# Last pair of tiles: both gates projected ahead of both ups, its looks and first list taken ahead of the FFN, its second prune inside the break

## The chip, the core and the metric

The kernel runs on one core of one Trainium2 chip. The metric is the device time of one execution in microseconds (us), the median of several runs. A core has engines with queues of their own that run side by side and wait for each other only through semaphores: TensorE (PE in the profile) for matmuls and transposes, VectorE (DVE), ScalarE (ACT), GpSimd (POOL), and SyncE (SP), which issues DMAs. PSUM has eight banks of 512 float32 per partition; matmuls write there and the other engines read it.

## The reference

1024 tokens of width H = 512 pass through four layers, each added to its input after a layer norm: a pruned gated MLP, an FFN with 4-bit weights, attention, and the same FFN again. The change is about the first two.

```python
def _L0_attn_a_ref(x, w_gate, w_up, w_down):      # I = 1376
    s = silu(einsum('bsh,ih->bsi', x, w_gate))
    k = int(0.5 * I)
    _, idx = top_k(-abs(s), k)                    # the k smallest of each row ...
    s = s with s[row, idx] = 0.0                  # ... are set to zero
    s = s * einsum('bsh,ih->bsi', x, w_up)
    return einsum('bsi,hi->bsh', s, w_down)

x = x + _L0_attn_a_ref(_layernorm(x), w_gate, w_up, w_down)
x = x + _L0_ffn_ref(_layernorm(x), ...)           # (silu(x @ gate) * (x @ up)) @ down, I = 1792
x = x + _L0_attn_b_ref(_layernorm(x), ...)
x = x + _L0_ffn_ref(_layernorm(x), ...)
```

## The kernel before, in words

All queues are written out by hand: what stands in an engine's program is done in that order. Matmul operands are split in a high and a low float16 part, so a product is three matmuls (`mm3`, lines 1458 to 1460).

**The pruned MLP.** The tokens are 8 tiles of 128, handled as 4 pairs (n = 0 to 3, tiles t = 2n and 2n+1). Per tile PE projects gate (`project(ga, ...)`) and up (`project(ua, ...)`): 36 matmuls into three banks each, at bank 0 or at bank 3. ACT's `gate(t)` applies silu to the gate (L712) and takes the absolute value and its row sum (L717; semaphore `ga_abs`). DVE's `product(t)` multiplies gate and up into `prod` (L1083; semaphore `ua_used`, which also says that the bank of the up is free).

**The cut of a pair.** The threshold of each row is found by six looks. `start(n)` (L962) makes a first guess for both tiles from the row sums; one look is `count(n, it)` on ACT (two passes, L680, one per tile, of 1376 elements) and `step(n, it)` on DVE (L968, L971), which moves the guess. After five steps and the sixth count DVE takes, for each tile, `mask` (L980: the values not above the guess) and `largest` (L984: the eight largest of them, the "list"), then `finish`, `verify_rows` and `verify` once for the pair, and `prune(t)` (L1073) once per tile.

**Down projection.** `turn` on PE transposes the pruned `prod` of a tile in three groups (L1467), ACT and DVE take each group out of PSUM as high and low part (`fill_h`, L664 and L933), and `pair_down` multiplies by the down weights. DVE adds the result to `x` (`down_added`, L1126). The down projection of pair n-1 stands on PE behind the projections of pair n: the three groups of its first tile are turned into banks 0 to 2 inside the last projection (`turns`, after three quarters of it), the rest is `pair_down(n-1, ...)`.

**The FFN's first chunk.** Each FFN runs in two chunks of 512 tokens. A chunk has 14 blocks (FB); per block PE computes gate and up in four groups each (L1607), ACT evicts the first group of either (L769), applies silu (L774) and makes the high part (L778), DVE adds the other six groups (L1216, L1227) and multiplies (`ffn_product`, L1233), POOL makes the low part (L552), and PE multiplies the result by the down weights (L1636, L1639). Chunk 0 needs tiles 0 to 3 only, so it starts while the last pair (tiles 6 and 7) isn't finished. The rest of that pair's selection is laid between the blocks by `last_pair(n)` on DVE and on ACT; after block 9 (`BREAK`) PE turns and projects down the last pair, which is called the break here. The layer norm of tiles 0 to 3 (`ln_stats`, `ln_rstd`, `ln_normed`, `ln_low`) is computed in the MLP's last pair.

Order on PE for the last pair before: gate 6, up 6, gate 7, up 7 (with `turns`), `pair_down(2, ...)` with the transposes of the FFN's input in it (`turn_rows`, L1556), then the FFN. The waits at these places: the gate of a tile waits for the silu of the tile ahead (bank 0), the up for `ua_used` of the tile ahead (bank 3).

## Time and profile before

| | us |
|---|---|
| median of 3 runs | 833.32 (831.39 to 833.72) |
| the profiled execution, its own time | 833.63 |
| its span (first to last instruction) | 831.8 |
| PE busy | 788.7 (95%) |
| DVE busy | 678.6 (82%) |
| ACT busy | 435.7 (52%) |
| POOL busy | 439.6 (53%) |

A row of a timeline gives the start, the duration, engine and line, and in brackets how long the engine had been idle before it and what ended that. Instructions overlap a little in the records: a 128x512 matmul is drawn 0.38 us long and starts 0.22 us after the one ahead. Times in the text are from the span's start.

### The profile page before, as it was taken

The page shows a single profiled execution, that of the slowest core. Times are in us where ns is not written, and L with a number is a line of the kernel's source. Part 1 is how long each engine was busy: PE and PEld are TensorE (multiplying, and loading weights), DVE is VectorE, ACT ScalarE, POOL GpSimd, SP SyncE. Part 2 cuts the span into 40 slices and gives each one's busy share as a digit, 9 for nine tenths or more (in the row PEclk, how much of TensorE's full clock was granted, in tenths as well). Part 3 has the DMA queues.
Part 4 walks back from the last instruction along what each step waited for, and adds up shares of the span by engine and source line. Part 5 has one row for each costly group of instructions (what it writes and reads, how often), then busy time and mean ns, then how long its engine had stood idle before and what let it go on. Part 6 is the DMA issues. An engine that isn't in the chain of part 4 may idle for free.

```text
span 831.8 us, 11788 instructions
## 1 busy us (share of the span) xinstructions
PE 788.7 (95%) x4073; PEld 329.4 (40%) x4073; DVE 678.6 (82%) x1173; ACT 435.7 (52%) x600; POOL 439.6 (53%) x636
## 2 busy tenths in 40 slices
PE   8998999998899999999999999999999999999995
PEld 4554454553344334445433212221223344444442
DVE  7786746769995979998857799999968898878884
ACT  6786547394332353343314488887864544454441
POOL 0397776986670648857574948946311321132121
PEclk9999999999999999999999999999999999999999
DMA  9756553441120430000170103214222000000001
GB/s 365 235 153 154 166 149 94 108 119 44 57 59 17 147 119 0 1 1 1 40 113 2 36 17 65 62 32 78 27 26 26 0 1 1 1 23 29 1 1 51
DMA packets 49177, 54.54 MB, mean 66 GB/s; under 512 B 11660, under 2 KB 40444, under 8 KB 49116
## 3 DMA queue, kind: packets, MB, share of 16 engines
q1 hardware_dynamic: 42076, 47.86, 21.4%
q0 software_dynamic: 7040, 5.92, 3.6%
q8 instruction: 32, 0.52, 0.3%
q14 instruction: 29, 0.24, 0.1%
HBM read 41.02 MB, written 2.10 MB: 52 GB/s over the span
## 4 chain that ended last, share of the span: by engine, by line
PE 57%; DVE 25%; issue 6%; ACT 4%; POOL 3%; DMA 2%; SPq 0%; DVEq 0%; ACTq 0%
PE ps L1607 14%; DVE work L1361 13%; PE ps L1458 8%; PE ps L1460 8%; PE ps L1459 8%; PE ps L1636 7%; PE ps L1639 4%; DVE wa L1216 3%; PE ps L1783 3%; DMA x<-in_x 2%; DVE wa L1227 2%; PE ps L1756 2%; ACT work L680 1%; PE ps L1467 1%; POOL wa L579 1%
## 5 line engine op out<-in xcount | busy, mean ns | idle before, releaser
L1607 PE MATMUL ps<-work,wf 128*128 128x512 f16 x896 | 231.0, 380 | 14.4 <-DVE wa L1227 7.3
L552 POOL TENSOR_TENSOR work<-work 128x512 f16<-128x512 f32 x56 | 64.8, 1158 | 195.7 <-ACT work L778 195.7
L1361 DVE TENSOR_REDUCE work<-ps 128x1 f16<-128x512 f32 x256 | 158.3, 683 | 11.2 <-PE ps L1756 11.2
L850 ACT ACTIVATE wa<-ps 128x1024 f32<-128x1024 f32 x128 | 125.8, 1027 | 44.8 <-PE ps L1769 44.6
L1227 DVE SCALAR_TENSOR_TENSOR wa<-ps,work,wa 128x512 f32<-128x512 f32 x168 | 125.3, 746 | 17.2 <-PE ps L1607 11.3
L1216 DVE SCALAR_TENSOR_TENSOR wa<-ps,work,wa 128x512 f32<-128x512 f32 x168 | 125.2, 745 | 13.9 <-ACT wa L769 9.7
L1607 PEld LDWEIGHTS ps<-work,wf 128*128 128x128 f16 x896 | 83.2, 98 | 131.4 <-DVE wa L1227 15.3
L1636 PE MATMUL ps<-wf,work 128*128 128x512 f16 x416 | 123.8, 379 | 1.5 <-POOL work L552 1.5
L769 ACT ACTIVATE wa<-ps,work 128x512 f32<-128x512 f32 x112 | 76.1, 679 | 92.0 <-PE ps L1607 91.9
L1458 PE MATMUL ps<-wa,work 128*128 128x512 f16 (+1 forms) x328 | 120.6, 368 | 1.8 <-DVE work L1349 0.7
L1459 PE MATMUL ps<-wa,work 128*128 128x512 f16 (+1 forms) x328 | 120.3, 367 | 0.0
L1460 PE MATMUL ps<-wa,work 128*128 128x512 f16 (+1 forms) x328 | 120.3, 367 | 0.0
L774 ACT ACTIVATE work<-wa 128x512 f32<-128x512 f32 x56 | 35.3, 630 | 77.4 <-DVE wa L1216 77.4
L1756 PE MATMUL ps<-work 48*128 48x512 f16 x224 | 68.1, 384 | 6.5 <-DVE work L1361 3.9
L680 ACT ACTIVATE work<-work,cur 128x1376 f16<-128x1376 f32 x48 | 68.8, 1435 | 6.5 <-DVE cur L971 3.8
L1639 PE MATMUL ps<-wf,work 128*128 128x512 f16 x208 | 70.4, 379 | 0.0
L525 POOL TENSOR_TENSOR work<-work 128x256 int32<-128x256 int32 x56 | 45.7, 816 | 42.5 <-DMA work<-in_gate_w 35.6
L1636 PEld LDWEIGHTS ps<-wf,work 128*128 128x128 f16 x416 | 40.3, 98 | 50.8 <-POOL work L552 4.0
L1769 PE MATMUL ps<-work 49*128 49x512 f16 x224 | 57.8, 381 | 1.5 <-ACT wa L850 1.5
L778 ACT ACTIVATE work<-work 128x512 f16<-128x512 f32 x56 | 35.3, 630 | 43.4 <-DVE work L1233 41.9
L1756 PEld LDWEIGHTS ps<-work 48*128 48x128 f16 x224 | 16.6, 93 | 89.3 <-DVE work L1361 82.8
L1458 PEld LDWEIGHTS ps<-wa,work 128*128 128x128 f16 x328 | 32.2, 98 | 37.1 <-DVE work L1349 2.2
(152 smaller groups left out, 1147.8 us busy)
## 6 DMA issues: line engine op xcount, KB each, us to landing
work<-in_gate_z SPq DMA_DIRECT2D x28, 128.0 KB, 2.9
work<-in_gate_w SPq DMA_DIRECT2D x28, 128.0 KB, 3.0
work<-in_up_z SPq DMA_DIRECT2D x28, 128.0 KB, 2.9
work<-in_up_w SPq DMA_DIRECT2D x28, 128.0 KB, 3.2
work<-in_down_z SPq DMA_DIRECT2D x28, 128.0 KB, 3.1
work<-in_down_w SPq DMA_DIRECT2D x28, 128.0 KB, 2.3
work<-in_down_s SPq DMA_DIRECT2D x28, 128.0 KB, 2.9
work<-in_qkvw SPq DMA_DIRECT2D x1, 3072.0 KB, 13.3
```

The lines of the kernel that those rows point to most:

```text
L680: act.activation(scratch16[:, j, :], v_abs[n % 2][:, j, :], ACT.Sign, scale=-1.0, bias=cur[:, j:j + 1], accum_out=signs[:, j:j + 1]).then_ ...
L850: act.activation(probs[kb % PB][:, t % 2, :, :], ps[:, 3 + t % 2 * 2:5 + t % 2 * 2, :], ACT.Exp, scale=HD ** -0.5).then_inc(exp_done, 1)
L1216: dve.scalar_tensor_tensor(gate_sum[n % 2], ps[:, (6, 5, 7)[g - 1], :], gate_scale(g, n), gate_sum[n % 2], ALU.mult, ALU.add).then_inc(dve ...
L1227: dve.scalar_tensor_tensor(up_sum[n % 2], ps[:, (6, 5, 7)[g - 1], :], up_scale(g, n), up_sum[n % 2], ALU.mult, ALU.add).then_inc(dve_evict ...
L1361: dve.tensor_reduce(maxima[:, p % 2, at:at + 1], ps[:, r % 3, :], AX, ALU.max).then_inc(max_done, 1)
L1458: pe.matmul(dst, st[0], mv[0], start=first, stop=False)
L1459: pe.matmul(dst, st[0], mv[1], start=False, stop=False)
L1460: return pe.matmul(dst, st[1], mv[0], start=False, stop=last)
L1607: mm = pe.matmul(ps[:, bank, :], w[:, g, ib * P:(ib + 1) * P], x_in[part][:, g, :], start=part == 0, stop=part == 1)
L1636: pe.matmul(ps[:, j, :], h_t[ib % 2][0][:, j * P:(j + 1) * P], fd[part][:, ib, :], start=ib == 0 and part == 0, stop=False)
L1639: pe.matmul(ps[:, i, :], h_t[ib % 2][1][:, i * P:(i + 1) * P], fd[0][:, ib, :], start=False, stop=False)
L1756: pe.matmul(ps[:, r % 3, :], stack_of(0, slot, 1)[rows, 0, qt * P:(qt + 1) * P], stack_of(1, slot, 1)[rows, 0, :], start=True, stop=True). ...
```

## The change

It touches the last pair (tiles 6 and 7) only.

- PE: gate 6 (bank 0), gate 7 (bank 3), up 6 (bank 0), up 7 (bank 3, with `turns`). Up 6 waits for the silu of tile 6, up 7 for that of tile 7. `turns`, which writes banks 0 to 2, waits for `ua_used` of tile 6 as well.
- ACT: silu and absolute value of both gates, three counts, the three fills of tile 4, a count, a fill, a count, two fills; the sixth count stands behind `norm`, ahead of the FFN's first block.
- DVE: the layer norm's statistics, `start`, step 0, product 6, steps 1 and 2, the three fills of tile 4, product 7, step 3, then fills, `ln_normed` and step 4, and the mask and list of tile 6 (into the space of the MLP's transposed input, `early_masked`) ahead of `ln_low`.
- Between the FFN's blocks DVE has: mask of tile 7 behind block 0, its list behind block 1, `finish` and `verify_rows` behind 3, `verify` behind 5, the prune of tile 6 behind 7. The prune of tile 7 stands in the break behind the first three fills. ACT has no count there.

```diff
@@ scalar @@
             def gate(t):
                 n, j = t // 2, t % 2
-                bank = 3 if t == 1 else 0
+                bank = 3 if t in (1, TILES - 1) else 0
...
+            count(PAIRS - 2, LOOKS - 1)
+            for t in range(TILES - 2, TILES):
+                gate(t)
+            for it in range(3):
+                count(PAIRS - 1, it)
+            for g in range(GB):
+                fill_h(g, g)
+            count(PAIRS - 1, 3)
+            fill_h(0, 0)
+            count(PAIRS - 1, 4)
+            fill_h(1, 1)
+            fill_h(2, 2)
...
             norm(0, x_t[0])
-            count(PAIRS - 1, LOOKS - 2)
+            count(PAIRS - 1, LOOKS - 1)
 
             def last_pair(n):
-                if n < 2:
-                    count(PAIRS - 1, LOOKS - 1, (n,))
@@ vector @@
+            last = PAIRS - 1
+            dve.wait_ge(da_added, CH)
+            ln_stats(sel, 0, range(CH))
+            ln_rstd(sel, 0, CH)
+            start(last)
+            step(last, 0)
+            product(TILES - 2)
+            step(last, 1)
+            step(last, 2)
+            for g in range(GB):
+                fill_h(g, g)
+            product(TILES - 1)
+            step(last, 3)
+            fill_h(0, 0)
+            ln_normed(0, range(CH))
+            step(last, 4)
+            fill_h(1, 1)
+            down_added(TILES - 4, TR)
+            fill_h(2, 2)
+            mask(last, 0, early_masked)
+            largest(0, early_masked)
+            ln_low(0, x_t)
+            down_added(TILES - 3, DO)
...
             def last_pair(n):
+                if n == 0:
+                    mask(last, 1)
                 if n == 1:
-                    mask(last, 0)
-                if n == 2:
-                    largest(0)
+                    largest(1)
                 if n == 3:
-                    mask(last, 1)
-                if n == 4:
-                    largest(1)
-                if n == 5:
                     finish(last)
                     verify_rows()
-                if n == 6:
+                if n == 5:
                     verify(last)
                 if n == 7:
                     prune(TILES - 2)
-                if n == 8:
-                    prune(TILES - 1)
                 if n == BREAK:
                     for g in range(GB):
                         fill_h(g, (4, 6, 5)[g])
+                    prune(TILES - 1)
@@ tensor @@
                     if hb == 2:
                         pe.wait_ge(ga_silu, t + 2)
+                        if n + 1 == PAIRS:
+                            pe.wait_ge(ua_used, t + 1)
...
+                if n + 1 == PAIRS:
+                    pe.wait_ge(tr_lo, x_fill(t) + 1)
+                    pe.wait_ge(ga_silu, t)
+                    project(ga, 0, t).then_inc(ga_full, 1)
+                    pe.wait_ge(tr_lo, x_fill(t + 1) + 1)
+                    pe.wait_ge(ua_used, t)
+                    project(ga, 3, t + 1).then_inc(ga_full, 1)
+                    pe.wait_ge(ga_silu, t + 1)
+                    project(ua, 0, t).then_inc(ua_full, 1)
+                    pe.wait_ge(ga_silu, t + 2)
+                    project(ua, 3, t + 1, turns).then_inc(ua_full, 1)
```

How the queues read at three places. First ACT, from the silu of tile 7 (`gate`, L712 before and L714 after); L664/L666 are the fills, L680/L682 the counts. Before:

```order
L712 ACTIVATE work<-ps 128x1376 [waits da_full,ga_full]
L717 ACTIVATE work,sums<-work 128x1376 [waits pruned,ga_silu]
L664 ACTIVATE work<-ps 128x512 [waits tr_full] x2
L664 ACTIVATE work<-ps 128x384 [waits tr_full]
L680 ACTIVATE work,signs<-work,cur 128x1376 [waits cut_ready]
L680 ACTIVATE work,signs<-work,cur 128x1376
```

The same place after:

```order
L714 ACTIVATE work<-ps 128x1376 [waits da_full,ga_full]
L719 ACTIVATE work,sums<-work 128x1376 [waits pruned,ga_silu]
L682 ACTIVATE work,signs<-work,cur 128x1376 [waits cut_ready]
L682 ACTIVATE work,signs<-work,cur 128x1376
L682 ACTIVATE work,signs<-work,cur 128x1376 [waits cut_ready]
L682 ACTIVATE work,signs<-work,cur 128x1376
L682 ACTIVATE work,signs<-work,cur 128x1376 [waits cut_ready]
L682 ACTIVATE work,signs<-work,cur 128x1376
L666 ACTIVATE work<-ps 128x512 [waits tr_full] x2
L666 ACTIVATE work<-ps 128x384 [waits tr_full]
```

Three counts of two passes have moved ahead of the three fills of tile 4. Next DVE, from `start` of the last pair (L962/L972); L968 and L971 (L978, L981) are a step, L933/L943 a fill, L1083/L1093 a product, L1111 `ln_normed`. Before:

```order
L962 TENSOR_SCALAR cur<-sums 128x2 [waits ga_abs,sel_step]
L933 TENSOR_TENSOR work<-ps,work 128x512 [waits tr_hi] x2
L933 TENSOR_TENSOR work<-ps,work 128x384 [waits tr_hi]
L1083 SCALAR_TENSOR_TENSOR work<-ps,work 128x1376 [waits ga_abs,ua_full]
L968 SCALAR_TENSOR_TENSOR frac<-signs,sums 128x2 [waits cut_ready,cut_counted]
L971 SCALAR_TENSOR_TENSOR cur<-frac,cur 128x2 [waits sel_step]
L1111 TENSOR_SCALAR work<-x,mean_var,rstd 128x512 x4
```

After:

```order
L972 TENSOR_SCALAR cur<-sums 128x2 [waits ga_abs,sel_step]
L978 SCALAR_TENSOR_TENSOR frac<-signs,sums 128x2 [waits cut_ready,cut_counted]
L981 SCALAR_TENSOR_TENSOR cur<-frac,cur 128x2 [waits sel_step]
L1093 SCALAR_TENSOR_TENSOR work<-ps,work 128x1376 [waits ga_abs,ua_full]
L978 SCALAR_TENSOR_TENSOR frac<-signs,sums 128x2 [waits cut_ready,cut_counted]
L981 SCALAR_TENSOR_TENSOR cur<-frac,cur 128x2 [waits sel_step]
L978 SCALAR_TENSOR_TENSOR frac<-signs,sums 128x2 [waits cut_ready,cut_counted]
L981 SCALAR_TENSOR_TENSOR cur<-frac,cur 128x2 [waits sel_step]
L943 TENSOR_TENSOR work<-ps,work 128x512 [waits tr_hi] x2
L943 TENSOR_TENSOR work<-ps,work 128x384 [waits tr_hi]
```

Product 6 now stands behind step 0, and the fills behind step 2. Last PE, where `turns` begins inside the last up projection. Before:

```order
L1458 MATMUL ps<-wa,work 128x352
L1459 MATMUL ps<-wa,work 128x352
L1460 MATMUL ps<-wa,work 128x352
L1467 MATMUL ps<-ident,work 128x128 [waits pruned,ga_silu]
L1467 MATMUL ps<-ident,work 128x128 x10
L1458 MATMUL ps<-wa,work 128x512
```

After:

```order
L1476 MATMUL ps<-wa,work 128x352
L1477 MATMUL ps<-wa,work 128x352
L1478 MATMUL ps<-wa,work 128x352
L1485 MATMUL ps<-ident,work 128x128 [waits pruned,ua_used,ga_silu]
L1485 MATMUL ps<-ident,work 128x128 x10
L1476 MATMUL ps<-wa,work 128x512
```

The first transpose has one more wait, for the product of tile 6.

## Rows read from the trace of the kernel before

**Rows 1.** Busy by stretch (PE, PEld, DVE, ACT, POOL, clock, DMA share, GB/s)

```profile
144.00:182.50 38.50, 38.50 (x210) 20.93 (x209) 27.84 (x69) 23.64 (x35) 34.52 (x56) 1.00 0.45 113
```

**Rows 2.** Timeline of DVE, from product 6 to the last pair's start

```profile
152.02 1.58 DVE L1083 SCALAR_TENSOR_TENSOR work<-ps,work 128x1376 f32<-128x1376 f32 x1
153.52 2.46 DVE L1089 BATCH_NORM_STATS2 stats<-x 128x6 f32<-128x512 f32 x4
...
160.35 0.17 DVE L962 TENSOR_SCALAR cur<-sums 128x2 f32<-128x2 f32 x1
```

**Rows 3.** Timeline of ACT, from the silu of tile 7 to the second look

```profile
157.32 1.32 ACT L712 ACTIVATE work<-ps 128x1376 f32<-128x1376 f32 x1 [11.15 <-PE ps L1460]
...
159.93 0.19 ACT L717 ACTIVATION_READ_ACCUMULATOR work<-work 128x1 f32 x1
162.99 1.47 ACT L664 ACTIVATE work<-ps 128x512 f16<-128x512 f32 x3 [2.87 <-PE ps L1467]
164.33 1.45 ACT L680 ACTIVATE work<-work,cur 128x1376 f16<-128x1376 f32 x1
...
167.09 0.20 ACT L680 ACTIVATION_READ_ACCUMULATOR work<-work,cur 128x1 f32 x1
167.83 1.44 ACT L680 ACTIVATE work<-work,cur 128x1376 f16<-128x1376 f32 x1 [0.54 <-DVE cur L971]
```

**Rows 4.** Timeline of DVE, the fills of tile 4 and product 7

```profile
163.62 1.75 DVE L933 TENSOR_TENSOR work<-ps,work 128x512 f16<-128x512 f32 x3 [3.09 <-ACT work L664]
165.50 1.59 DVE L1083 SCALAR_TENSOR_TENSOR work<-ps,work 128x1376 f32<-128x1376 f32 x1
```

**Rows 5.** Timeline of PE: up 7, its turns, pair_down, the FFN's first block

```profile
157.12 0.38 PE L1458 MATMUL ps<-wa,work 128*128 128x512 f16 x1
...
162.35 1.36 PE L1467 MATMUL ps<-ident,work 128*128 128x128 f32 x11
...
165.29 0.38 PE L1458 MATMUL ps<-wa,work 128*128 128x512 f16 x1
...
182.49 1.98 PE L1607 MATMUL ps<-work,wf 128*128 128x512 f16 x8
```

**Rows 6.** PE's longest stall of the MLP, in the timeline

```profile
70.03 2.26 PE L1467 MATMUL ps<-ident,work 128*128 128x128 f32 x11 [2.81 <-DVE work L1073]
```

**Rows 7.** Busy by stretch, behind that stall (columns as in group 1)

```profile
70.30:73.60 3.30, 3.30 (x15) 2.33 (x14) 3.30 (x5) 2.46 (x4) 3.12 (x5) 0.51 0.42 112
```

**Rows 8.** Timeline of ACT, high parts of blocks 0, 1, 2, 7 and 8 of chunk 0

```profile
190.58 0.63 ACT L778 ACTIVATE work<-work 128x512 f16<-128x512 f32 x1 [0.96 <-DVE work L1233]
197.53 0.63 ACT L778 ACTIVATE work<-work 128x512 f16<-128x512 f32 x1 [2.37 <-DVE work L1233]
203.91 0.63 ACT L778 ACTIVATE work<-work 128x512 f16<-128x512 f32 x1 [1.54 <-DVE work L1233]
...
238.43 0.63 ACT L778 ACTIVATE work<-work 128x512 f16<-128x512 f32 x1 [2.06 <-DVE work L1233]
245.33 0.63 ACT L778 ACTIVATE work<-work 128x512 f16<-128x512 f32 x1 [2.14 <-DVE work L1233]
```

**Rows 9.** Timeline of PE in chunk 1: the same group three blocks apart

```profile
355.00 1.03 PE L1607 MATMUL ps<-work,wf 128*128 128x512 f16 x4
...
373.12 1.03 PE L1607 MATMUL ps<-work,wf 128*128 128x512 f16 x4
```

**Rows 10.** Timeline of DVE in the FFN's first blocks

```profile
183.48 0.67 DVE L971 SCALAR_TENSOR_TENSOR cur<-frac,cur 128x2 f32<-128x2 f32 x1
...
188.34 0.75 DVE L1216 SCALAR_TENSOR_TENSOR wa<-ps,work,wa 128x512 f32<-128x512 f32 x1 [0.69 <-ACT wa L769]
...
192.44 2.14 DVE L980 SCALAR_TENSOR_TENSOR work<-work,cur 128x1376 f32<-128x1376 f32 x1
```

**Rows 11.** Timeline of DVE in the break: fills 2 and 3

```profile
249.17 1.16 DVE L933 TENSOR_TENSOR work<-ps,work 128x512 f16<-128x512 f32 x2 [1.25 <-ACT work L664]
```

**Rows 12.** Timeline of PE in the break: the first turn of tile 7

```profile
251.26 0.60 PE L1467 MATMUL ps<-ident,work 128*128 128x128 f32 x4
```

More of the change, by code:

```diff
@@ L183, in hybrid_layers @@
         xn_a = work[:, at:at + H]
+        early_masked = work[:, at - HB * 2 * P:at - HB * 2 * P + IA]
+        assert at - HB * 2 * P + IA <= FREE
         assert at + H <= FREE
@@ L737, in _ @@
                 .then_inc(scales_ready, 1)
-            for n in range(1, PAIRS):
+            for n in range(1, PAIRS - 1):
                 t = 2 * n
@@ L744, in _ @@
                     count(0, LOOKS - 1)
-                if n + 1 < PAIRS:
-                    fill_x(t + 2)
+                fill_x(t + 2)
                 gate(t + 1)
@@ L750, in _ @@
                 count(n, 0)
-                if n + 1 < PAIRS:
-                    fill_x(t + 3)
+                fill_x(t + 3)
                 for g in range(GB):
@@ L755, in _ @@
                     fill_h(g, g)
-                if n + 1 < PAIRS:
-                    count(n, 4)
+                count(n, 4)
+            count(PAIRS - 2, LOOKS - 1)
[10 more added lines that the diff above has]
+            fill_h(2, 2)
             def norm(i, high, places=range(CH)):
@@ L974, in _, with mask @@
             GOAL = K_ZERO + 3.5
-            def mask(n, j):
+            def mask(n, j, into=masked):
                 if j == 0:
@@ L979, in mask, with largest @@
                 v = v_abs[n % 2][:, j, :]
-                sel.did(dve.scalar_tensor_tensor(masked, v, cur[:, j:j + 1], v, ALU.is_le, ALU.mult))
+                sel.did(dve.scalar_tensor_tensor(into, v, cur[:, j:j + 1], v, ALU.is_le, ALU.mult))
                 sel.settle()
-            def largest(j):
-                sel.did(dve.max(top8[:, j, :], masked))
+            def largest(j, of=masked):
+                sel.did(dve.max(top8[:, j, :], of))
                 sel.settle()
@@ L1081, in product @@
                 dve.wait_ge(ga_abs, t + 1)
-                bank = 0 if t == 0 else 3
+                bank = 0 if t in (0, TILES - 2) else 3
                 dve.scalar_tensor_tensor(p, psf[:, bank * 512:bank * 512 + IA], HS / WS, p, ALU.mult, ALU.mult)\
@@ L1177, in _ @@
                 prune(t - 1)
-                if n > 1:
+                if n == 1 or n + 1 == PAIRS:
+                    pass
+                else:
                     product(t)
-                    if n + 1 < PAIRS:
-                        fill_x(t + 2)
-                        normed(t + 3)
+                    fill_x(t + 2)
+                    normed(t + 3)
                 if n + 1 == PAIRS:
-                    dve.wait_ge(da_added, CH)
-                    ln_stats(sel, 0, range(CH))
-                    ln_rstd(sel, 0, CH)
+                    break
                 start(n)
@@ L1191, in _ @@
                 step(n, 0)
-                if n + 1 < PAIRS:
-                    fill_x(t + 3)
-                else:
-                    ln_normed(0, range(CH))
+                fill_x(t + 3)
                 for g in range(GB):
@@ L1199, in _ @@
                     if g == GB - 2:
-                        down_added(t - 2, DO if n + 1 < PAIRS else TR)
-                if n + 1 < PAIRS:
-                    step(n, 4)
-                    down_added(t - 1, TR)
-                else:
-                    ln_low(0, x_t)
-                    down_added(t - 1, DO)
-                    step(n, LOOKS - 2)
+                        down_added(t - 2, DO)
+                step(n, 4)
+                down_added(t - 1, TR)
+            last = PAIRS - 1
[21 more added lines that the diff above has]
+            down_added(TILES - 3, DO)
             def add_gate(d0, n, g):
@@ L1273, in ffn_chunk @@
                 ffn_blocks(CHUNKS * FB * f + FB * c, D_CHUNK * (CHUNKS * f + c), between)
-            last = PAIRS - 1
             def last_pair(n):
+                if n == 0:
+                    mask(last, 1)
                 if n == 1:
-                    mask(last, 0)
-                if n == 2:
-                    largest(0)
+                    largest(1)
                 if n == 3:
-                    mask(last, 1)
-                if n == 4:
-                    largest(1)
-                if n == 5:
                     finish(last)
                     verify_rows()
-                if n == 6:
+                if n == 5:
                     verify(last)
@@ L1570, in turns @@
                             turn(n - 1, 0, g, g)
-                for j in range(2):
+                for j in range(2 if n + 1 < PAIRS else 0):
                     pe.wait_ge(tr_lo, x_fill(t + j) + 1)
@@ L1582, in _ @@
                         project(ua, 3, t + 1, turns).then_inc(ua_full, 1)
[L1583 to L1586 removed]
+                    if n >= 2:
+                        pe.wait_ge(da_added, t - 2)
+                    normed(t + 2 + j)
+                if n + 1 == PAIRS:
[9 more added lines that the diff above has]
+                    project(ua, 3, t + 1, turns).then_inc(ua_full, 1)
                 if n == 1:
```

4 lines of the change are left out of this document (removed).

## The prediction

> **What bounds the kernel now.** I read the busy shares by stretch first. From 144.00 to 182.50, the last pair and its layer norm, PE is busy 38.50 of 38.50 us [rows 1]: every look, fill and product of ACT and DVE there is hidden behind matmuls, and nothing can be won, only lost, by moving them. Next the chunk's rhythm. Blocks of chunk 1 that carry no selection work come every (373.12 - 355.00) / 3 = 6.04 us [rows 9]. In chunk 0 the eight steps from the high part of block 0 to that of block 8 take 245.33 - 190.58 = 54.75 us [rows 8], 6.43 more than 8 x 6.04: here DVE, with masks, lists and prunes between its additions, sets the pace. So the change takes work from where DVE bounds and puts it where PE bounds. The question is whether ACT and DVE have the room there in time. That is read from the timelines of the two engines ahead of the first look.
>
> **What it takes out of the FFN.** A block behind which a mask stands takes 197.53 - 190.58 = 6.95, so the mask costs 0.91; a list 203.91 - 197.53 = 6.38, costs 0.34; a prune 245.33 - 238.43 = 6.90, costs 0.86 [rows 8, 9]. Out of the steps between blocks 0 and 8 go both masks (1.82), one list (0.34) and one prune (0.86): 3.02 us. `finish` and `verify` only change places. The last step of the looks no longer stands just ahead of DVE's first addition (0.67 us for its second instruction [rows 10]), of which ACT's first eviction would hide most: -0.2, between 0 and -0.5.
>
> **What it puts back into the FFN.** The mask of tile 7 now stands behind block 0, where DVE sat idle 0.69 us until ACT had evicted [rows 10]. It lasts 2.14 as the mask two blocks on does; 2.14 - 0.69 = 1.45 us late. I take +1.4 (from 0, if the start has more slack than this idle time, to 2.1). The prune of tile 7 stands in the break behind fills that end at 249.17 + 1.16 = 250.33 [rows 11]; PE wants to turn that tile at 251.26 [rows 12]. A pass over 1376 elements takes 1.58 us [rows 2] to 2.14 [rows 10]: done at 251.9 to 252.5, plus 0.1 for the signal. PE stalls 0.7 to 1.3; I take +0.9. All the fills and matmuls behind it shift with it. FFN in all: -3.0 - 0.2 + 1.4 + 0.9 = **-0.9 us**.
>
> **What it does ahead of the FFN.** PE first. All four projections are equally long: 165.29 - 157.12 less 1.20 for the turns = 6.97 us [rows 5], so gate 7 ends one projection earlier, near 150.15, and up 7 still runs from 157.12 and reaches its turns at 162.35. The new bank waits ahead of them cost nothing: silu 7, which begins 6.97 earlier than now, near 150.35, and takes 1.32 [rows 3], is done 5 us before up 7 wants its bank, and silu 6 as long before up 6. The row sums of tile 7 stand near 159.93 + 0.19 - 6.97 = 153.15.
>
> But DVE does not come to `start` then. It is in an unbroken chain up to 152.02, then had product 6 (1.50 to the next start) and the layer norm's statistics and roots from 153.52 to 160.35 [rows 2]. Product 6 moves behind step 0; the norm stays ahead of `start`. So `start` moves from 160.35 to 158.85 only: the gate that is ready 7 us earlier buys 1.5 us.
>
> From there the chain of looks runs between two engines: a count of two passes lasts 167.29 - 164.33 = 2.96, and from its end to the next count 0.54 goes by for the step [rows 3]. `start` is done at 159.02, count 0 runs 159.06 to 162.02, step 0 ends at 162.5, product 6 takes 1.59 [rows 4] from 162.6: done near **164.2**. PE has stood at its turns since 162.35 and needs banks 0 to 2: a stall of 1.9 us that isn't there now. The turns (1.20) and the last quarter (1.74) then end at 167.2.
>
> The fills of tile 4 stand behind three looks on both engines. Counts 1 and 2 run 162.54 to 165.50 and 166.04 to 169.0. The ACT fill starts at 169.0; DVE's first fill starts 163.62 - 162.99 = 0.63 later and takes 0.6 (a third of 1.75) [rows 3, 4]: `pair_down` can start at **170.3**, where it starts at 165.29 now. A second stall of 3.1 us. Together 5.0 us, whatever happens to the first, since the second end follows from the looks, not from PE.
>
> Is something later still? I laid the rest out with the same durations. Product 7 171.5 to 173.1, step 3 at 174.0, `ln_normed` done near 177.7, when PE, after the 33 matmuls (0.22 each) and 11 transposes (1.20) of a tile, wants to turn those rows at 170.3 + 8.4 = 178.7: 1 us of room. Fills 2 and 3 of tile 5 near 178.8 and 180.1, wanted at 183 and 185.6. Mask and list of tile 6 until 183.8, `ln_low` until 186.3; the FFN wants it at 170.3 + (182.49 - 165.29) = 187.5 [rows 5]. The sixth count is over near 184.1. So the move costs **+5.0 us** (from 4.0, if DVE's small instructions run faster, to 6.5, if one of these margins of 1 us is used up).
>
> **The clock.** In the MLP now, PE once waits 2.81 us [rows 6], and behind it the granted clock is 0.51 from 70.30 to 73.60 [rows 7], the lower of the two levels (1.2 for 2.4 GHz): 3.3 us at half speed, so 1.6 us lost. The new stall of 3.1 us is longer than that one and has another of 1.9 us just ahead; a slow stretch behind the first would be hidden in the second, one behind the second is paid. I add +1.6 (from 0 to 1.7). The Trainium skill ("TensorE: Matmul & The Clock Gate", section "Part 1: The HAM clock gate") says that the chip's watching isn't tied to where a kernel is, so the same kernel pays differently from run to run. By the row the price is 1.6 every time; by that rule it comes in some runs only, and where it stays out in most, the time is the first rival's. One execution can't show which holds.
>
> **The sum.** -0.9 + 5.0 + 1.6 = +5.7 us. The profiled execution took 833.63, its span 831.8; the median of the runs is 0.3 below the first. From the median: 833.3 + 5.7 = **839.0 us**.
>
> **Rivals.**
> First, the stalls come but the clock stays up: for it, that a single drop is thin evidence and that 2.9 us of work (the turns and the last quarter) lie between the two stalls; against it, that the one stall of this length behind the start did lower the clock [rows 6, 7]. 833.3 + 4.1 = 837.4.
>
> Second, the FFN gives nothing back: the blocks freed of masks don't fall to 6.04 because POOL, which unpacks down weights in chunk 0 and not in chunk 1, or ACT is next. Each of the four freed blocks would stay near 6.4, the 3.0 shrinks to 1.6, or the margins ahead of the FFN break as well: 840.5 to 842. For it: in chunk 0 no block now runs at 6.04. Against: POOL and ACT are busy only about half of the span, and DVE's selection work explains the 6.43 us.
>
> Third, not slower: the looks are in time. One mechanism: `start` comes when the sums do, at 153.2 instead of 158.85, and everything behind it 5.7 earlier; the fill is then ready at 164.6, ahead of PE's 165.29, product 6 at 158.6, ahead of 162.35. No stall, no clock, and the sum is the FFN's alone: 833.3 - 0.9 = 832.4; with the mask free behind block 0, 831.0. It decides at 5.0 us: that is how much earlier than I have it the third count would have to end. Against it stands the order on DVE, where the norm's 6.8 us are ahead of `start`.
>
> **How the numbers follow.** Forecast (stalls and clock) 0.47, at 839.0; first rival 0.31, at 837.4; second 0.14, at 841; third 0.08, at 831 to 832.5. The stalls' bound of 4.0 and a mask that is free behind block 0 take the first rival down by 1.0 and 1.4, to 835.0; stalls of 6.5 and a mask at 2.1 take the forecast up by 1.5 and 0.7, to 841.2. The range 835.0 to 841.2 leaves out the third and about half of the second. A measurement here tells 0.3% from no change, 2.5 us: under 830.8 is faster, over 835.8 slower. Faster 0.03, within 0.3% 0.12 (the third rival and the lowest end of the first), slower 0.85.
>
> **What would show it.** Right: PE idle about 1.9 us ahead of the turns of tile 4, released by product 6, and about 3 us ahead of `pair_down`, released by DVE's fill; `start` only some 1.5 us earlier than before; the FFN's first group near 187.5 at full clock or 189 with a stretch at half clock behind 170; blocks without selection work at 6.04 to 6.1; about 1 us of stall in the break released by the prune. Wrong: no stall at either place, or `start` near 153; the mask behind block 0 without effect; blocks that stay at 6.4. The clock term is wrong if the granted clock stays at 1.00 behind the second stall.

## The result, and the profile after

| | before | changed |
|---|---|---|
| median of 13 runs each, us | 833.32 (830.49 to 833.79) | 836.56 (834.46 to 840.35) |
| ratio | | 1.0046, 95% interval 1.0036 to 1.0057 |
| profiled execution, us | 833.63 | 836.76 |
| its span, us | 831.8 | 834.9 |
| granted clock over the span | 0.996 | 0.995 |

The changed kernel is slower, by 3.8 us by the ratio and 3.2 by the medians. In a later comparison it had a median of 837.98 (ratio 1.0053, 1.0034 to 1.0072). Its runs spread over 6 us, those of the kernel before over 3.3.

The stretch that was full of matmuls before [rows 1] isn't any more. Busy by stretch, of the changed kernel, with the columns of that group; the second and third row are the stretches behind its first and its second stall:

```profile
144.00:187.00 43.00, 38.84 (x201) 21.20 (x200) 31.66 (x71) 26.16 (x39) 38.37 (x60) 0.96 0.41 109
164.00:167.30 3.30, 3.30 (x14) 2.59 (x14) 0.36 (x2) 2.84 (x5) 2.86 (x6) 0.52 0.50 117
170.20:173.60 3.40, 3.35 (x18) 1.87 (x19) 3.03 (x5) 2.75 (x5) 3.06 (x6) 1.00 0.46 127
```

PE is without work for 4.2 of 43 us. Where, its timeline shows (the lines that answer to [rows 5]):

```profile
163.83 2.58 PE L1485 MATMUL ps<-ident,work 128*128 128x128 f32 x11 [2.48 <-issue]
...
170.25 0.38 PE L1476 MATMUL ps<-wa,work 128*128 128x512 f16 x1 [1.68 <-DVE work L943]
...
187.44 1.98 PE L1637 MATMUL ps<-work,wf 128*128 128x512 f16 x8
```

The first stall ends when the turns of tile 4 begin, the second with `pair_down`, released by DVE's fill. The profile has no releaser for the first and writes "issue"; DVE's timeline shows it, since product 6 (L1093) ends 0.1 us ahead of it. The DVE rows answer to [rows 2, 4]:

```profile
151.42 2.46 DVE L1099 BATCH_NORM_STATS2 stats<-x 128x6 f32<-128x512 f32 x4
...
158.26 0.17 DVE L972 TENSOR_SCALAR cur<-sums 128x2 f32<-128x2 f32 x1
161.46 0.16 DVE L978 SCALAR_TENSOR_TENSOR frac<-signs,sums 128x2 f32<-128x2 f32 x1 [3.03 <-ACT work L682]
161.66 0.57 DVE L981 SCALAR_TENSOR_TENSOR cur<-frac,cur 128x2 f32<-128x2 f32 x1
162.15 1.58 DVE L1093 SCALAR_TENSOR_TENSOR work<-ps,work 128x1376 f32<-128x1376 f32 x1
...
169.43 1.74 DVE L943 TENSOR_TENSOR work<-ps,work 128x512 f16<-128x512 f32 x3
```

And ACT, which answers to [rows 3]: the silu of tile 7 starts at 149.19, its sums are there at 152.0, and then ACT waits 6.49 us for `start`:

```profile
149.19 1.32 ACT L714 ACTIVATE work<-ps 128x1376 f32<-128x1376 f32 x1 [4.18 <-PE ps L1478]
...
151.80 0.19 ACT L719 ACTIVATION_READ_ACCUMULATOR work<-work 128x1 f32 x1
158.47 1.44 ACT L682 ACTIVATE work<-work,cur 128x1376 f16<-128x1376 f32 x1 [6.49 <-DVE cur L972]
```

In the FFN the high parts [rows 8] now read:

```profile
196.31 0.63 ACT L790 ACTIVATE work<-work 128x512 f16<-128x512 f32 x1 [1.87 <-DVE work L1258]
202.70 0.63 ACT L790 ACTIVATE work<-work 128x512 f16<-128x512 f32 x1 [1.82 <-DVE work L1258]
208.38 0.63 ACT L790 ACTIVATE work<-work 128x512 f16<-128x512 f32 x1 [0.84 <-DVE work L1258]
...
241.27 0.63 ACT L790 ACTIVATE work<-work 128x512 f16<-128x512 f32 x1 [1.70 <-DVE work L1258]
246.95 0.63 ACT L790 ACTIVATE work<-work 128x512 f16<-128x512 f32 x1 [0.91 <-DVE work L1258]
```

From block 0 to block 8 that is 50.64 us, where it was 54.75 before. The steps are 6.39, 5.68, 7.80, 5.68, 6.83, 5.69, 6.89, 5.68: each block without selection work takes 5.68. The waits of PE for DVE at `finish`, `verify` and the prune of tile 6 show what these cost PE. Before:

```profile
222.95 0.60 PE L1607 MATMUL ps<-work,wf 128*128 128x512 f16 x2 [1.58 <-DVE wa L1227]
229.43 0.61 PE L1607 MATMUL ps<-work,wf 128*128 128x512 f16 x2 [0.26 <-DVE wa L1227]
...
236.25 0.61 PE L1607 MATMUL ps<-work,wf 128*128 128x512 f16 x2 [0.60 <-DVE wa L1227]
```

Changed:

```profile
214.08 0.61 PE L1637 MATMUL ps<-work,wf 128*128 128x512 f16 x2 [1.22 <-DVE wa L1252]
226.59 0.60 PE L1637 MATMUL ps<-work,wf 128*128 128x512 f16 x2 [0.25 <-DVE wa L1252]
239.10 0.60 PE L1637 MATMUL ps<-work,wf 128*128 128x512 f16 x2 [0.25 <-DVE wa L1252]
```

`finish` and the prune cost PE 0.36 and 0.35 us less than before, `verify` as much as before. In the break PE waits 0.52 us for the prune of tile 7, which takes 1.64 there:

```profile
253.58 0.65 PE L1485 MATMUL ps<-ident,work 128*128 128x128 f32 x4 [0.52 <-DVE work L1083]
```

The difference of the two spans is accounted for by five pieces:

| piece | before | changed | difference |
|---|---|---|---|
| up to the FFN's first group | 182.49 | 187.44 | +4.95 |
| from there to the high part of block 0 | 8.09 | 8.87 | +0.8 |
| blocks 0 to 8 | 54.75 | 50.64 | -4.1 |
| block 8 to 9, over the break | 24.27 | 25.02 | +0.75 |
| block 10 to 11 | 6.22 | 6.95 | +0.7 |

Their sum is 3.1, the difference of the spans. The last row belongs to the runs and not to the change: block 10 to 11 also took 6.95 in a trace of the kernel before with idle matmuls added, and 6.22 in one of the changed kernel with such matmuls; which of the two a trace has goes with the length of a few small DVE instructions.

### The profile page after: what moved, and what is told of

It is laid out like the page before. It is cut to its first block, busy times and chain, and to the rows that moved or that the text cites. A ratio compares the mean times of both kernels' runs of the same rounds, so it can differ in the third digit from the quotient of the medians.

```text
span 834.9 us, 11789 instructions
## 1 busy us (share of the span) xinstructions
PE 789.5 (95%) x4073; PEld 329.9 (40%) x4073; DVE 679.2 (81%) x1173; ACT 435.9 (52%) x600; POOL 437.6 (52%) x636
## 4 chain that ended last, share of the span: by engine, by line
PE 52%; DVE 28%; ACT 8%; issue 5%; POOL 3%; DMA 2%; SPq 0%; DVEq 0%; ACTq 0%
PE ps L1637 15%; DVE work L1379 13%; PE ps L1666 7%; PE ps L1476 6%; PE ps L1478 6%; PE ps L1477 6%; ACT work L682 4%; PE ps L1669 4%; DVE wa L1241 3%; PE ps L1813 3%; DMA x<-in_x 2%; PE ps L1786 2%; DVE wa L1252 2%; DVE work L1083 1%; POOL wa L581 1%
## 5 line engine op out<-in xcount | busy, mean ns | idle before, releaser
L682 ACT ACTIVATE work<-work,cur 128x1376 f16<-128x1376 f32 x48 | 68.8, 1435 | 13.9 <-DVE cur L972 8.9
```

Of the source, the lines that this page charges most:

```text
L682: act.activation(scratch16[:, j, :], v_abs[n % 2][:, j, :], ACT.Sign, scale=-1.0, bias=cur[:, j:j + 1], accum_out=signs[:, j:j + 1]).then_ ...
```

## The experiments

**The norm's roots behind `start`.** The first question is why the looks come late. The edit on DVE:

```diff
             ln_stats(sel, 0, range(CH))
-            ln_rstd(sel, 0, CH)
             start(last)
+            ln_variance(sel, 0, CH)
+            better_root(sel, 0, CH)
+            better_root(sel, 0, CH)
             step(last, 0)
             product(TILES - 2)
+            better_root(sel, 0, CH)
             step(last, 1)
```

> The changed kernel, with one edit on VectorE: `start` of the last pair stands behind the four bn_stats, and the layer norm's variance and roots run while ScalarE counts (variance, first root and two of three refinements between `start` and step 0, the third behind product 6). Theory (the looks start late because the norm stands ahead of `start`, and TensorE waits for the third look): `start` moves 4.3 us ahead, pair_down starts 4.3 earlier and some 0.7 us or less of stall is left ahead of it, the stall ahead of the turns of tile 4 is gone. Time about 4.2 us under the changed kernel, near or just under the kernel before. Rival (the stalls come from the order of fills and products on the queues, whenever `start` comes): a gain under 1 us.

Measured: 833.61 us (before in the same runs 833.45), ratio 1.0003 (0.9993 to 1.0014), so 4.4 us under the changed kernel's 837.98. `start` stands at 154.22, the turns have no stall, and PE's timeline has one left:

```profile
162.40 1.36 PE L1488 MATMUL ps<-ident,work 128*128 128x128 f32 x11
...
167.09 0.38 PE L1479 MATMUL ps<-wa,work 128*128 128x512 f16 x1 [1.59 <-DVE work L943]
```

The move of one 4.3 us stretch of small instructions gave back about what it lasts (4.4 us by the medians, 4.0 by the spans of the two traces, 831.8 and 835.8). That the norm stands ahead of `start` is what makes the looks late. The stall left was 1.6 and not 0.7.

**The fills behind the second look.** The other end of the same wait:

```diff
@@ scalar @@
-            for it in range(3):
+            for it in range(2):
                 count(PAIRS - 1, it)
             for g in range(GB):
                 fill_h(g, g)
+            count(PAIRS - 1, 2)
             count(PAIRS - 1, 3)
@@ vector @@
             step(last, 1)
-            step(last, 2)
             for g in range(GB):
                 fill_h(g, g)
             product(TILES - 1)
+            step(last, 2)
+            ln_normed(0, range(CH))
             step(last, 3)
             fill_h(0, 0)
-            ln_normed(0, range(CH))
             step(last, 4)
             fill_h(1, 1)
             down_added(TILES - 4, TR)
             fill_h(2, 2)
+            ln_low(0, x_t)
             mask(last, 0, early_masked)
             largest(0, early_masked)
-            ln_low(0, x_t)
```

> The changed kernel, with the three fills of tile 4 behind the second look instead of the third on ScalarE and VectorE; step 2, ln_normed and step 3 follow, and ln_low stands ahead of the mask and list of tile 6. Theory (pair_down waits for the third look): pair_down starts as soon as the last projection is done, 3.1 us earlier; the stall of about 2 us ahead of the turns stays, since product 6 keeps its place behind step 0. Time about 2 to 3 us under the changed kernel (a part may come back where the looks, ended later than the matmuls now, hold ln_low). Rival (TensorE's stall isn't the price, the FFN's start is set by VectorE's list and ln_low): no gain or a loss, since their end doesn't move.

Measured: 834.16 us, ratio to the kernel before 1.0012 (0.9999 to 1.0025), 3.8 us under the changed kernel's median in the same comparison, more than the 2 to 3 expected. The stall ahead of the turns stays at 2.37 us, the one ahead of `pair_down` is gone. The wait for the third look is real, and either end of it can be moved.

**Product 6 first.** Are the two stalls both paid?

```diff
             start(last)
+            product(TILES - 2)
             step(last, 0)
-            product(TILES - 2)
             step(last, 1)
```

> The changed kernel, with product 6 ahead of step 0 on VectorE. Theory (only the second of the two stalls sets the time, the first is hidden in it): the stall ahead of the turns is gone or under 0.3 us, the one ahead of pair_down grows from about 2 to 4 or 5 us, pair_down starts within 0.2 us of where it does. At a full clock the time is the same within 0.3 us; one long stall may lower the clock behind it, where the half-speed stretch is paid: up to 1.7 us slower. Rival (both stalls are paid): 1.9 to 2.5 us faster.

Measured: 838.47 us against 837.98, ratio to the kernel before 1.0056 (1.0043 to 1.0069) against 1.0053. PE's timeline:

```profile
162.40 1.36 PE L1485 MATMUL ps<-ident,work 128*128 128x128 f32 x11
...
171.72 0.59 PE L1476 MATMUL ps<-wa,work 128*128 128x512 f16 x1 [6.21 <-DVE work L943]
```

The first stall went whole into the second, 6.21 us, and nothing was won: only the end of the second counts. Here the clock behind it fell, and the slow stretch was paid:

```profile
171.70:175.00 3.30, 3.28 (x8) 1.15 (x9) 2.85 (x4) 2.86 (x5) 2.96 (x6) 0.50 0.47 125
```

The price of the clock can't be read from the two medians, 0.5 apart; the intervals overlap. The trace shows it in its place: from the start of `pair_down` to the FFN's first group 19.2 us go by here (171.72 to 190.93), and 17.2 in the changed kernel (170.25 to 187.44), where the clock behind the second stall was full. A slow stretch that no wait hides cost 2.0 us.

**The changed kernel again**, beside these three:

> The changed kernel as it is, beside the three others: 3 to 4 us over the kernel before, as in its own runs. If the runs spread over more than 3 us again, the profile and the spread bear on the clock: a stall whose slow stretch is sometimes hidden and sometimes paid.

Measured: 837.98 us (834.53 to 840.84, 8 runs). In this trace PE reached its turns near 162.3, as in the kernel before, and `pair_down` began at 171.15, so the two stalls cost 5.9 us there, not 5.0. The difference is on DVE: `start` begins at 159.20 and takes 0.66, where the prediction had it at 158.85 and 0.17 long:

```profile
159.20 0.66 DVE L972 TENSOR_SCALAR cur<-sums 128x2 f32<-128x2 f32 x1
...
163.11 0.16 DVE L981 SCALAR_TENSOR_TENSOR cur<-frac,cur 128x2 f32<-128x2 f32 x1
```

Behind the first stall the clock stood at 0.58 from 165 to 168, behind the second at 1.00 from 171.1 to 174.5.

Every run also has its mean granted clock over the span. Of the 21 runs of the changed kernel in the two comparisons, the six at 0.996 or above took 834.5 to 836.4 us and the three at 0.992 took 839.9 to 840.8; the twelve between lie from 834.5 to 839.0. A stretch of 3.3 us at half clock lowers such a mean by 0.5 x 3.3 / 835 = 0.002, so the three longest runs had two or three such stretches more than the six. That goes with a clock that is paid in some executions; where in these runs it fell isn't on record.

**Matmuls without use in both stalls**, to hold the clock up:

```diff
                         if n + 1 == PAIRS:
+                            pe.wait_ge(da_added, t - 2)
+                            keep_busy(14)
                             pe.wait_ge(ua_used, t + 1)
...
                 else:
+                    keep_busy(12)
+
                     def first_rows(g):
```

> The changed kernel with matmuls without use in both stalls ahead of the FFN: 14 of 256 columns ahead of the wait for product 6, 12 ahead of the wait for tile 4's fill (about 1.5 and 1.3 us at full clock, inside stalls of 2.4 and 1.5 to 3). No real work moves. Theory (part of the loss is the clock: it falls behind the stalls, hidden in some runs and paid in others): the granted clock stays at 1.00 from 161 to 175, the median falls by 0.5 to 1.5 us against the changed kernel's and its runs spread over less. Rival (the looks alone set the time and the clock is never paid): the same time within 0.3 us.

Measured: 837.70 us (836.6 to 839.07, 5 runs), ratio to the kernel before 1.0055 (1.0041 to 1.0068). No gain is seen against the changed kernel's 836.56 and 837.98. The fillers did not do what they were there for: 1.53 and 2.15 us of stall were left, and in the profiled execution the clock stayed at 1.00 behind the first (165 to 168) but fell behind the second (0.62 from 172 to 176), where it is paid: 18.9 us from `pair_down` to the FFN's first group (171.57 to 190.46), 1.7 more than in the changed kernel's two traces. So the median of this run doesn't tell the price of the clock. The spread was 2.5 us instead of 6, but over five runs only.

**The stall at 70 us, filled, in the kernel before.** The prediction took the clock's price from this stall [rows 6, 7]. The edit, at the turns of pair 1:

```diff
                         if n == 1:
                             pe.wait_ge(pads_zero, 4)
+                            pe.wait_ge(scales_ready, 1)
+                            keep_busy(20)
                         pe.wait_ge(pruned, t - 1)
```

> The kernel before, with 20 matmuls of 256 columns without use ahead of PE's wait for the first prune (its stall of 2.81 us at 70). Theory (that stall lowers the clock for 3.3 us in most runs, which is what splits this kernel's times into a group near 831.5 and one near 833.5): the clock stays at 1.00 behind it, and the times lie near 831.5: 1.2 to 2 us under the kernel before. Rival (the two groups have another cause): no change of the median, two groups again.

Measured: 833.20 us against 833.23, ratio 1.0001 (0.9992 to 1.001). The theory isn't borne out. The clock did stay up (1.00 from 70 to 74), and PE gained time there, but part of it went into a stall that the kernel before doesn't have:

```profile
73.54 0.63 PE L1467 MATMUL ps<-ident,work 128*128 128x128 f32 x4 [0.89 <-DVE work L933]
```

ACT and DVE aren't ready for PE's next turn. The half-speed stretch there had been in part the cover of a wait. In this trace PE is still 1.1 us ahead at the last pair's turns (161.25 against 162.35), 0.54 of it because the prune was ready earlier (turns at 69.49 against 70.03); the median shows nothing of it. All 11 runs had a mean clock of 0.997 or 0.998, and their times still fall into two groups (831.8 to 832.5, 833.1 to 834.0), so the groups don't come from this drop. In the same comparison the 13 runs of the kernel before at 0.997 or above had a median of 832.74 and the 13 at 0.996 or below 833.57: a high clock and a short time go together, but making the clock high did not make the time short. One reservation stays untested: the fillers end at 69.5, and in other traces the turns began at 68.50 and 68.91, so in such executions the fillers themselves would hold PE back.

**No stalls: both edits together.**

```diff
@@ scalar @@
-            for it in range(3):
+            for it in range(2):
                 count(PAIRS - 1, it)
             for g in range(GB):
                 fill_h(g, g)
+            count(PAIRS - 1, 2)
@@ vector @@
-            ln_rstd(sel, 0, CH)
             start(last)
+            ln_variance(sel, 0, CH)
+            better_root(sel, 0, CH)
+            better_root(sel, 0, CH)
             step(last, 0)
             product(TILES - 2)
+            better_root(sel, 0, CH)
             step(last, 1)
-            step(last, 2)
             for g in range(GB):
                 fill_h(g, g)
             product(TILES - 1)
+            step(last, 2)
...
```

> The changed kernel with both edits of the first two runs: the norm's roots behind `start`, and the fills of tile 4 behind the second look, ln_low ahead of the list of tile 6. Theory (those two waits are the whole price of the move; the FFN part is a gain): no stall of PE ahead of the FFN, pair_down starts within 0.2 us of where the kernel before starts it, and the time is 1.5 to 2 us under the kernel before, which the first run's trace gives as the worth of the FFN part. Rival (the FFN's gain is lost again somewhere behind): equal to the kernel before.

Measured: 830.85 us (829.78 to 831.68, 11 runs) against 833.23, ratio 0.9976 (0.9967 to 0.9985). This beats both kernels, 2.0 us under the kernel before by the ratio, 2.4 by the medians, and 5.7 and 7.1 under the changed one's two medians. PE has no stall from the turns to the FFN:

```profile
160.57 1.36 PE L1489 MATMUL ps<-ident,work 128*128 128x128 f32 x11
...
166.11 0.60 PE L1489 MATMUL ps<-ident,work 128*128 128x128 f32 x4
```

**The same with the stall at 70 filled.**

```diff
                             pe.wait_ge(pads_zero, 4)
+                            pe.wait_ge(scales_ready, 1)
+                            keep_busy(20)
```

> The kernel without stalls of the run before, with the 20 matmuls without use at the stall at 70 as well: the two gains add, 3 to 4 us under the kernel before, if the clock theory of that stall holds; no further gain if not.

Measured: 830.74 us, ratio 0.9971 (0.9962 to 0.9981). No second gain is seen. The trace of the kernel without stalls had a full clock from 70 to 74 already, so the two traces don't test the clock here; the medians alone do.

**The FFN part undone, in the kernel without stalls.**

```diff
             fill_h(2, 2)
             ln_low(0, x_t)
-            mask(last, 0, early_masked)
-            largest(0, early_masked)
...
             def last_pair(n):
-                if n == 0:
-                    mask(last, 1)
-                if n == 1:
-                    largest(1)
-                if n == 3:
+                if n == 1:
+                    mask(last, 0)
+                if n == 2:
+                    largest(0)
+                if n == 3:
+                    mask(last, 1)
+                if n == 4:
+                    largest(1)
+                if n == 5:
                     finish(last)
                     verify_rows()
-                if n == 5:
+                if n == 6:
                     verify(last)
...
+                if n == 8:
+                    prune(TILES - 1)
                 if n == BREAK:
                     for g in range(GB):
                         fill_h(g, (4, 6, 5)[g])
-                    prune(TILES - 1)
```

> The kernel without stalls (the norm's roots behind `start`, fills behind the second look), but with the FFN part of the change undone: both masks and lists behind blocks 1 to 4, `finish` behind 5, `verify` behind 6, the prunes behind 7 and 8. The six looks are still over ahead of the FFN. Theory (all of the gain of 2.0 to 2.4 us lies in DVE's selection work taken out from between the blocks, none in the looks): within 0.5 us of the kernel before, block steps of 6.95, 6.4, 6.95, 6.4, 7.8, 6.5, 6.9, 6.9. Rival (having the looks out of the FFN is worth something by itself): 1 us or more under the kernel before.

Measured: 833.65 us against 834.06, ratio 0.9992 (0.9983 to 1.0001), which can't be told from the kernel before. The steps were 6.94, 6.38, 6.95, 6.38, 7.38, 6.48, 6.90, 6.91; the `finish` step was 0.4 shorter than expected, as it also was in the kernel before with fillers (7.37). With all six looks ahead of the FFN and no stall, nothing clear of the noise is won until DVE's selection work leaves the blocks; up to 1.4 us lies within the interval.

**The prune of tile 7 behind block 8**, in the kernel without stalls:

```diff
+                if n == 8:
+                    prune(TILES - 1)
                 if n == BREAK:
                     for g in range(GB):
                         fill_h(g, (4, 6, 5)[g])
-                    prune(TILES - 1)
```

> The kernel without stalls, with the prune of tile 7 behind block 8 instead of in the break. Theory (it costs 0.52 to 0.75 in the break, where PE waits for it, and 1.2 behind block 8, of which a third or so comes back in block 9): the step to block 8 goes from 5.68 to 6.9, the break is 0.5 to 0.75 shorter; 0.1 to 0.4 us slower in all, which the runs hardly tell from none. Rival (the break's wait is hidden anyway, since PE waits there for fills too): 0.8 us slower.

Measured: 831.89 us against 834.06, ratio 0.9963 (0.995 to 0.9977); the kernel without stalls had 0.9976 (0.9967 to 0.9985) in its own comparison. The two can't be told apart. In the trace the step to block 8 went from 5.68 to 6.91, and the step over the break from 25.01 to 24.27: the wait of the break is a real one and is worth 0.74. Behind block 8 the prune costs 1.23 by the trace, 0.5 more than in the break, which is less than the times resolve.

**`finish` in the block ahead of `verify`**, in the kernel without stalls:

```diff
-                if n == 3:
+                if n == 4:
                     finish(last)
                     verify_rows()
```

> The kernel without stalls, with `finish` and `verify_rows` behind block 4 instead of 3, so that `verify` follows in the very next block. Theory (a free block right behind a loaded one gives back 0.36 us, 5.68 against 6.04; a free block behind a free one gives nothing, 6.04): steps from block 0 on near 6.39, 5.68, 6.04, 7.8, 6.5, 5.68, 6.9, 5.68, a sum of 50.7 to 51.0 against 50.64, the free block ahead of `finish` at 6.04. Rival (free blocks run at 5.68 wherever they stand, 6.04 being no bound in this chunk): the sum stays at or under 50.6 and both free blocks in a row are near 5.68.

Measured in one run: steps of 6.39, 5.67, 5.68, 7.80, 6.83, 5.69, 6.90, 5.68, a sum of 50.64, the same as without the edit. My expectation fell: a second free block in a row takes 5.68 as well. But 6.04 is PE's pace nevertheless. In that trace the same PE group of two neighbouring blocks stands 6.05 apart, in one of the free blocks:

```profile
202.50 1.03 PE L1641 MATMUL ps<-work,wf 128*128 128x512 f16 x4
...
208.55 1.03 PE L1641 MATMUL ps<-work,wf 128*128 128x512 f16 x4
```

So DVE gains on PE by 0.37 us in each free block, and how much it has gained decides how long PE stands in the next loaded one. Behind two free blocks PE waited 0.85 us for DVE at `finish`, and 0.61 at `verify`:

```profile
214.53 0.60 PE L1641 MATMUL ps<-work,wf 128*128 128x512 f16 x2 [0.85 <-DVE wa L1256]
...
221.35 0.60 PE L1641 MATMUL ps<-work,wf 128*128 128x512 f16 x2 [0.61 <-DVE wa L1256]
```

Behind one free block, in the kernel without stalls, it is 1.22 at `finish` and 0.25 at `verify`:

```profile
207.35 0.61 PE L1641 MATMUL ps<-work,wf 128*128 128x512 f16 x2 [1.22 <-DVE wa L1256]
...
219.86 0.60 PE L1641 MATMUL ps<-work,wf 128*128 128x512 f16 x2 [0.25 <-DVE wa L1256]
```

The sums are 1.46 and 1.47: 0.37 less at one place, 0.36 more at the other. In the kernel before, the same two waits were 1.58 and 0.26, with every block between 0 and 8 loaded.

This trace bears on the clock as well. Up to the FFN's first chunk its kernel is that of the prune behind block 8. In both, PE's stall at 70 us ends at 70.08, but behind it the clock is 0.67 there (70 to 74) and 1.00 here. The prune behind block 8:

```profile
70.08 1.39 PE L1490 MATMUL ps<-ident,work 128*128 128x128 f32 x11 [2.96 <-DVE work L1084]
...
162.40 1.36 PE L1490 MATMUL ps<-ident,work 128*128 128x128 f32 x11
```

`finish` in the block ahead of `verify`:

```profile
70.08 1.39 PE L1489 MATMUL ps<-ident,work 128*128 128x128 f32 x11 [2.98 <-DVE work L1084]
...
162.07 1.36 PE L1489 MATMUL ps<-ident,work 128*128 128x128 f32 x11
```

With the full clock PE is only 0.3 us ahead at the last pair's turns: of the time lost at half clock at 70 us, that much was left, in this one pair of traces.

## Why the prediction was right, and where it was not

The time was forecast at 839.0, in a range of 835.0 to 841.2; it is 836.56, and 837.98 in the second comparison. The direction and the mechanism of the two stalls were right, the size was too large: +5.7 forecast from the median, +3.2 to +4.5 measured. Both medians lie nearer the first rival's 837.4 than the forecast. Two steps missed, the clock and the pricing of the FFN's blocks.

- **The looks start late because the norm stands ahead of `start`.** Right, and shown by the first run: 4.3 us of roots moved, 4.4 us back.
- **Two stalls, at the turns and ahead of `pair_down`, of which only the end of the second counts.** Right. `pair_down` was forecast at 170.3 and began at 170.25, the FFN at 187.5 and began at 187.44. But the agreement is partly luck. In this execution the stall at 70 us was shorter and the clock behind it stayed at 1.00, PE was 1.2 us ahead by its turns, and DVE 0.6 ahead at `start` (158.26 against 158.85); the stalls, with the slow stretch between them, cost 6.1 us from there. In the second trace, with PE where the forecast had it, they cost 5.9. There the term of 5.0 was 0.9 too small, since `start` came 0.35 later and took 0.5 longer than it was drawn.
- **What is later still.** Nothing was: `ln_low` was done at 185.7 (forecast 186.3), `ln_normed` before PE's turn.
- **The FFN gives back 3.0 between blocks 0 and 8.** Too small: 4.1. The step that failed is the pricing of each item by itself against 6.04. The list, priced at 0.34, was absorbed: 6.39 + 5.68 is two blocks of PE's pace. The free blocks also took 0.36 from the cost of `finish` and 0.37 from that of the prune of tile 6 (by pairs of steps: 7.80 + 5.68 and 6.89 + 5.68 against 2 x 6.04), but nothing from `verify`, which cost 0.44 before and after. 3.02 and these three make 4.1.
- **The mask behind block 0 costs 1.4, the start gains 0.2.** Net 1.2 forecast, 0.8 measured. The mask was 1.64 long there and not 2.14: the length was read from a block in which POOL works beside it, and behind block 0 POOL stands idle from 186.6 to 197.0. In all traces the pass took 2.13 to 2.15 behind blocks 1, 3, 7 and 8, and 1.64 or 1.65 behind block 0 and in the break. The one exception is the run with the fills behind the second look: there POOL was still working behind block 0, and the mask took 1.90. POOL's instruction beside a long pass was long as well (L539, 1.63 against 0.41 a block later). The changed kernel:

```profile
191.73 1.64 DVE L990 SCALAR_TENSOR_TENSOR work<-work,cur 128x1376 f32<-128x1376 f32 x1
...
236.24 2.13 DVE L1083 SCALAR_TENSOR_TENSOR work<-work,thresh 128x1376 f32<-128x1376 f32 x1
237.02 1.63 POOL L539 TENSOR_SCALAR work<-work 128x256 f32<-128x256 int32 x1
...
243.91 0.41 POOL L539 TENSOR_SCALAR work<-work 128x256 f32<-128x256 int32 x1
```

  No run moved POOL's work to test this; what is shown is that the long pass and the long POOL instruction come together.
- **The prune in the break costs 0.9.** 0.74 by the trace of the prune behind block 8; the wait was 0.52, and the prune took 1.64.
- **The clock adds 1.6.** This step failed as a price for the typical run. In both traces of the changed kernel the clock fell behind the first stall, where the second hides it, not behind the second. The prediction had named that case as hidden and then put all the weight on the other. And the row that gave the price [rows 6, 7] was no proof of one: behind a stall of the same length there, a full clock instead of 0.67 left PE only 0.3 us ahead, and filling the stall gained nothing measurable. The size itself was near: where the clock fell behind the second stall, in two traces of variants (0.50 and 0.62), it cost 2.0 and 1.7 us. It is paid in some runs, then, and the mean clocks of the 21 runs fit that; how often, and that it makes the whole spread, was not shown.
- **The rivals.** The second, that the freed blocks don't fall to 6.04, was wrong. The third, no stall and a time of 831.0 to 832.4, was wrong for this kernel, since its condition isn't met, and close to what came when its condition was nearly met by two edits of the order: 830.85. It had said that 5.0 us decide. The first edit brought `start` 4 to 5 us ahead (154.22 against 158.26 and 159.20), and the second let the fills wait for two looks instead of three.

The Trainium skill's rule that the chip's watching isn't tied to the kernel's place ("TensorE: Matmul & The Clock Gate", section "Part 1: The HAM clock gate") fits the traces: of stalls at the same place of the program, at 70 us, some are followed by a slow stretch (2.81 us and a clock of 0.57 from 70 to 74 in the kernel before, 2.40 and 0.67 in the run with fillers in the last pair) and some are not (2.35 and 1.00 in the changed kernel's first trace, 2.98 and 1.00 in the last run's). How much of a run's time follows from it is not shown.

## What to carry to other kernels

Work taken from a stretch where one engine sets the pace is worth what the trace of that stretch says, but only if the place it goes to has slack in time and not only in busy share: here PE had none, and a gain of some 2 us was paid for with 5 to 6. When an early input brings nothing, look at what stands ahead of its first user on that user's own queue; moving a few small instructions behind it gave back all of the loss. Price a half-clock stretch only where no later wait of the same engine would absorb it.

## What the runs showed of the hardware

- A clock drop can be nearly free. Behind two stalls of the same length at 70 us (2.96 and 2.98) the clock was 0.67 in one trace and 1.00 in the other, and 92 us later PE was 0.3 us apart. Filling the stall kept the clock at 1.00 and gave a ratio of 1.0001 (0.9992 to 1.001) in one kernel, and 0.9971 against 0.9976 in another. Behind a stall that no later wait absorbs, a slow stretch cost 1.7 and 2.0 us.
- Fillers of 1.7 and 1.5 us in stalls of 3.2 and 3.6 us: the clock was 1.00 behind the first and 0.62 from 172 to 176 behind the second.
- DVE's instructions over two elements per partition lasted 0.15 to 0.7 us for the same work from one execution to the next (L972: 0.17 and 0.66). The layer norm's chain from its statistics to `start` took 6.84 and 7.14 us in the two traces of the changed kernel.
- DVE's pass over 1376 elements with two inputs (mask or prune) took 2.13 to 2.15 us between blocks in which POOL works and 1.64 or 1.65 where POOL is idle or nearly so (1.90 behind block 0 in the one trace in which POOL was still working there); the list, with one input of the same length, took 1.58 to 1.60 at both.
